# Weight jobs two tiles later, two batches gathered for both choices at once, unread products left out

**Profiler page.** One profiled execution on the slowest core, in us unless ns is written; L12 is line 12 of the kernel. 1 busy time (PEld: TensorE's weight loads), 2 busy tenths in 40 slices (PEclk: granted clock), 3 DMA queues, 4 the chain that ended last, 5 costly groups with the idle time before them and its releaser, 6 DMA issues. The chain is left out here.

```text
span 966.3 us, 17203 instructions
## 1 busy us (share of the span) xinstructions
PE 884.0 (91%) x5680; PEld 477.5 (49%) x5680; DVE 587.2 (61%) x1300; ACT 421.8 (44%) x642; POOL 340.4 (35%) x519
## 2 busy tenths in 40 slices
PE   5999999999999819999999999568889999999997
PEld 4566676676674414555545544323334444444443
DVE  1377788788787523334444422133599999998862
ACT  4223333334333203222233321313568888887853
POOL 1001212212212321111111110661479877666662
PEclk9999999999998869999999999979999999999999
DMA  9222232233231233444444421761312211000000
GB/s 319 83 69 89 79 100 91 78 100 90 79 99 47 88 103 105 126 128 130 127 125 131 132 88 54 142 94 16 45 23 47 45 35 24 24 13 14 23 23 34
DMA packets 63815, 78.77 MB, mean 82 GB/s; under 512 B 16169, under 2 KB 35241, under 8 KB 63729
## 3 DMA queue, kind: packets, MB, share of 16 engines
q1 hardware_dynamic: 54976, 59.01, 19.0%
q0 software_dynamic: 8752, 18.65, 10.2%
HBM read 58.45 MB, written 18.79 MB: 80 GB/s over the span
## 5 line engine op out<-in xcount | busy, mean ns | idle before, releaser
L982 PE MATMUL e_H<-W13T,e_xT 128*128 x312 | 141.9, 598 | 0.0
L955 POOL DMA_INDIRECT e_xg<-rows_in,e_ids x39 | 38.4, 985 | 197.2 <-PE e_X L975 189.2
L1595 DVE TRANSPOSE_TENSOR_REDUCE c_part<-c_S 128x64 f32<-128x2048 f32 x32 | 74.0, 2313 | 40.9 <-PE c_S L1342 40.9
L982 PEld LDWEIGHTS e_H<-W13T,e_xT 128*128 128x128 f32 x312 | 56.8, 192 | 57.2 <-issue 57.0
L1059 DVE SCALAR_TENSOR_TENSOR e_g<-e_H,e_ids,e_sg 128x256 f32<-128x256 f32 x39 | 18.9, 484 | 107.2 <-ACT e_sg L1018 104.7
L996 PE MATMUL e_Y<-W2T,e_gT 128*128 x156 | 75.2, 604 | 1.9 <-DVE e_y L1064 1.4
L1294 POOL TENSOR_TENSOR c_hg<-c_h,c_g 128x512 f32<-128x512 f32 (+1 forms) x48 | 60.5, 1261 | 15.3 <-DVE c_h L1661 15.2
L540 PE MATMUL a_F<-R 128*128 128x512 f32 x128 | 63.4, 641 | 1.9 <-DVE R L740 1.9
L1502 ACT ACTIVATE c_PT<-c_S 128x2048 f32<-128x2048 f32 x32 | 60.2, 1882 | 10.8 <-PE c_S L1353 10.8
L1018 ACT ACTIVATE e_sg<-e_H 128x256 f32<-128x256 f32 x39 | 14.9, 383 | 111.8 <-PE e_H L982 111.8
L734 DVE RECIPROCAL a_inv<-a_N 128x512 f32<-128x512 f32 x16 | 53.7, 3358 | 12.1 <-PE a_N L521 12.1
(11 more groups left out here) (235 smaller groups left out, 1828.9 us busy)
## 6 DMA issues: line engine op xcount, KB each, us to landing
a_wn<-in_L_ffn_W SPq DMA_DIRECT2D x48, 256.0 KB
slots_out<-e_y SPq DMA_DIRECT2D x39, 256.0 KB, 2.0
a_absn<-in_L_ffn_gate_w SPq DMA_DIRECT2D x16, 352.0 KB, 3.1
e_wst<-in_L_ffn_gate_w SPq DMA_DIRECT2D x22, 256.0 KB, 3.5
rows_in<-a_xn SPq DMA_DIRECT2D x16, 256.0 KB, 2.0
out<-CTX SPq DMA_DIRECT2D x16, 256.0 KB, 2.0
X<-in_x SPq DMA_DIRECT2D x1, 3584.0 KB, 19.2
a_absn<-in_L_ffn_down_w SPq DMA_DIRECT2D x16, 176.0 KB, 3.3
```

Of the source, the lines that this page charges most:

```text
L955: pool.indirect_dma_start(out=xg[:, b % 2, :], out_offset=None, in_=rows_in, in_offset=bass.IndirectOffsetOnAxis(ap=ids[:, b, 0:1].bitcast ...
L982: last = pe.matmul(HB[1 - p][:], xT[:, 1 - p, c, :], at(W13T, e, c), start=(c == 0), stop=(c == HC - 1))
L1595: dve.tensor_reduce(part[:, b % 2, :, s, :], S[:].rearrange("p (g n q) -> p g n q", g=4, q=SLOT), AX.X, ALU.max, apply_transpose=True).the ...
```

**Starting point.**

- measured time, median of 3: 968.03 us (966.87 to 968.84)
- profiled execution: 968.07 us, span 966.3 us
- TensorE products (PE): 884.0 us, 91% of the span
- VectorE (DVE): 587.2 us, 61%
- ScalarE (ACT): 421.8 us, 44%
- GpSimd (POOL): 340.4 us, 35%

**Computes.**

```python
x = x + _L0_xattn_ref(_layernorm(x), ctx_512, Wq, Wkv_expand, Wout)     # causal, 16 heads
x = x + _L0_ffn_ref(_layernorm(x), Wg, W1, W2, W3, bias)                # 8 experts, 2 per token
x = x + _L1_xattn_ref(_layernorm(x), ctx_512, ctx_512)                  # 32 query, 8 key heads
x = x + _L1_ffn_ref(_layernorm(x), gate_w, down_w, gate_norm_w, down_norm_w)
# experts:  g = silu(x @ W1.T) * (x @ W3.T) * weight_of_choice;  out = g @ W2.T
# L1 ffn:   weights rounded to -1, 0, 1 and rows of x and h to 8 bits, then
#           h = gate * sigmoid(gate) * up;  y = h @ down_w.T
```

**Change tried.** In the expert stage job n goes with tile n + 2 in place of tile n. The loads of jobs 0 and 1 are issued before the tiles, and tile b issues that of the job two ahead; CTX, until now loaded ahead of the first weight block, is loaded at tile 22. In the last stage the rows of both choices of batches 0 and 1 are gathered at once, without accumulation, into the tiles th and ga, which are not yet in use, and VectorE adds them to X. The other batches are gathered as before, but three rounds later than they were. Two memsets go from GpSimd to VectorE. The unread products are left out of the last rounds of stage 1 and of the whole last stage, but for one; those of the first rounds of stage 1 stay.

```diff
@@ -577,8 +577,6 @@
                 run(step, b, *args)
                 if 0 <= b < B and i < 4:
                     warm_up(N, 3)
-                if 0 <= b < B and i > B + 3:
-                    warm_up(S, 3)
...
@@ -861,6 +859,9 @@
...
+    JOBS_AT = 2
...
@@ -903,7 +904,8 @@
 
         def run(body):
             for b in range(NB):
-                body(b, b % 2, b // 2, "gate" if b < GATE_TILES else "down" if b < GATE_TILES + IC else None)
+                n = b - JOBS_AT
+                body(b, b % 2, b // 2, n if 0 <= n < GATE_TILES + IC else None)
...
@@ -919,21 +921,29 @@
                 row = sp.value_load(m["start"][0:1, i:i + 1], min_val=0, max_val=ZERO_ROW)
                 sp.dma_start(ids[:, i, :], table[bass.ds(row, P), :]).then_inc(ld_ids[i % 4], 16)
 
+            def load(n):
+                if n >= GATE_TILES + IC:
+                    return
+                need(sp, wq_r, n - 1)
+                if n < GATE_TILES:
+                    sp.dma_start(wst[:, n % 2, :], gate_w[n * P:(n + 1) * P, :]).then_inc(ld_wst[n % 2], 16)
+                else:
+                    k = n - GATE_TILES
+                    sp.dma_start(wst[:, n % 2, :].rearrange("p (t n) -> p t n", n=P),
+                                 down_w[:, k * P:(k + 1) * P].rearrange("(t p) n -> p t n", p=P)).then_inc(ld_wst[n % 2], 16)
+
             for i in range(4):
                 entries(i)
-            sp.dma_start(m["CTX"][:], ctx.rearrange("b p d -> p b d")).then_inc(ld_ctx, 16)
+            for n in range(2):
+                load(n)
 
             def body(b, p, j, job):
+                if b == GATE_TILES:
+                    sp.dma_start(m["CTX"][:], ctx.rearrange("b p d -> p b d")).then_inc(ld_ctx, 16)
                 if 4 <= b + 2 < SLOT_TILES:
                     entries(b + 2)
-                if job:
-                    need(sp, wq_r, b - 1)
-                    if job == "gate":
-                        sp.dma_start(wst[:, p, :], gate_w[bass.ds(b * P, P), :]).then_inc(ld_wst[p], 16)
-                    else:
-                        sp.dma_start(wst[:, p, :].rearrange("p (t n) -> p t n", n=P),
-                                     down_w[:, bass.ds((b - GATE_TILES) * P, P)].rearrange("(t p) n -> p t n", p=P)
-                                     ).then_inc(ld_wst[p], 16)
+                if job is not None:
+                    load(job + 2)
                 if stage(b, 3):
                     sp.wait_ge(y_e, b - 2)
                     sp.dma_start(slots_out[bass.ds((b - 3) * P, P), :], y[:, 1 - p, :]).then_inc(stored[1 - p], 16)
...
@@ -982,11 +992,11 @@
                         last = pe.matmul(HB[1 - p][:], xT[:, 1 - p, c, :], at(W13T, e, c), start=(c == 0),
                                          stop=(c == HC - 1))
                     last.then_inc(h_done, 1)
-                if job:
-                    pe.wait_ge(wq_done, b + 1)
-                    need(pe, wq_e, b)
+                if job is not None:
+                    pe.wait_ge(wq_done, job + 1)
+                    need(pe, wq_e, job)
                     for c in range(4):
-                        last = pe.transpose(WB[:, c * P:(c + 1) * P], wq[:, p, c * P:(c + 1) * P], identb[:])
...
@@ -1040,18 +1050,18 @@
                     then(dve.tensor_tensor(m["pos"][:, c, :], rows[:], m["row_in"][:, c, :], ALU.add))
 
             def body(b, p, j, job):
-                if job:
-                    k = 0 if job == "gate" else 1
-                    dve.wait_ge(ld_wst[p], 16 * (j + 1))
-                    need(dve, wq_done, b)
-
-                    dve.tensor_scalar(wr[:], wst[:, p, :], m["wscale"][:, k:k + 1], ROUND, ALU.mult,
+                if job is not None:
+                    k, q = 0 if job < GATE_TILES else 1, job % 2
+                    dve.wait_ge(ld_wst[q], 16 * (job // 2 + 1))
+                    need(dve, wq_done, job)
+
+                    dve.tensor_scalar(wr[:], wst[:, q, :], m["wscale"][:, k:k + 1], ROUND, ALU.mult,
                                       ALU.add).then_inc(wq_r, 1)
-                    dve.wait_ge(wq_r, b + 1)
-                    need(dve, wq_t, b - 1)
+                    dve.wait_ge(wq_r, job + 1)
+                    need(dve, wq_t, job - 1)
                     dve.tensor_scalar(wr[:], wr[:], -ROUND, 1.0, ALU.add, ALU.min).then_inc(wq_m, 1)
-                    dve.wait_ge(wq_m, b + 1)
-                    dve.tensor_scalar(wq[:, p, :], wr[:], -1.0, None, ALU.max).then_inc(wq_done, 1)
+                    dve.wait_ge(wq_m, job + 1)
+                    dve.tensor_scalar(wq[:, q, :], wr[:], -1.0, None, ALU.max).then_inc(wq_done, 1)
...
@@ -1237,6 +1249,13 @@
                                         in_offset=bass.IndirectOffsetOnAxis(ap=m["pos"][:, 0, b:b + 1], axis=0),
                                         compute_op=ALU.add).then_inc(got0[b % 4], 16)
 
+            def gather_both(b):
+
+                for c, room in enumerate((th, ga)):
+                    pool.indirect_dma_start(out=room[:, b * H:(b + 1) * H], out_offset=None, in_=slots_out,
+                                            in_offset=bass.IndirectOffsetOnAxis(ap=m["pos"][:, c, b:b + 1], axis=0)
+                                            ).then_inc((got0, got1)[c][b], 16)
+
...
@@ -1299,20 +1318,20 @@
                 pool.tensor_scalar(hg[:, b % 2, :], hg[:, b % 2, :], mh[:, b % KEEP:b % KEEP + 1], ROUND, ALU.mult,
                                    ALU.add).then_inc(hr_done, 1)
 
-            for b in range(AHEAD):
+            for b in range(AT_ONCE):
+                gather_both(b)
+            for b in range(AT_ONCE, AHEAD):
                 gather0(b)
-            pool.memset(xn[:, :, :, :, HD1:], 0.0).then_inc(padded, 1)
-            pool.memset(nround[:], -ROUND).then_inc(padded, 1)
-            for b in range(AHEAD):
+            for b in range(AT_ONCE, AHEAD):
                 gather1(b)
 
             for i in range(ROUNDS):
-                if i + 3 >= AHEAD:
-                    run(gather0, i + 3)
+                if i - 0 >= AHEAD:
+                    run(gather0, i - 0)
                 run(norm4, i - 7)
                 run(weigh_h, i - 9, 1)
-                if i + 1 >= AHEAD:
-                    run(gather1, i + 1)
...
@@ -1428,7 +1447,6 @@
                     last.then_inc(down_done, 1)
 
 
-            warm_up(GB, 24)
 
...
@@ -1438,39 +1456,29 @@
                 turn(S[:, (k % 4) * 512:(k % 4 + 1) * 512], [src[:, c * P:(c + 1) * P] for c in range(4)], ident
                      ).then_inc(kT_t, 1)
 
-            warm_up(GB, 20)
-
-            def go(step, b, *args):
-
-                run(step, b, *args)
-                if 0 <= b < B and i < 9:
-                    warm_up(GB, 3)
-                if 0 <= b < B and i > B + 7:
-                    warm_up(S, 3)
-
             for i in range(ROUNDS):
-                go(gate, i - 10, 1)
-                go(outputs_t, i - 8, 0)
-                go(down, i - 12, 0)
...
+                run(gate, i - 10, 1)
+                run(outputs_t, i - 8, 0)
+                run(down, i - 12, 0)
...
@@ -1580,9 +1588,12 @@
...
+            dve.memset(xn[:, :, :, :, HD1:], 0.0).then_inc(padded, 1)
+            dve.memset(nround[:], -ROUND).then_inc(padded, 1)
 
             def stats_3(b):
-                dve.wait_ge(got1[b % 4], 16 * (b // 4 + 1))
+                if b >= AT_ONCE:
...
@@ -1691,6 +1702,14 @@
                 dve.scalar_tensor_tensor(xo[:, b % 2, :], UB[:], dqd[:, b % KEEP:b % KEEP + 1], X[:, b, :], ALU.mult,
                                          ALU.add).then_inc(out_done, 1)
 
+            for b in range(AT_ONCE):
+                dve.wait_ge(got0[b], 16)
+                dve.wait_ge(got1[b], 16)
+                step.then(dve.tensor_tensor(th[:, b * H:(b + 1) * H], th[:, b * H:(b + 1) * H], ga[:, b * H:(b + 1) * H],
+                                            ALU.add))
+                step.then(dve.tensor_tensor(X[:, b, :], X[:, b, :], th[:, b * H:(b + 1) * H], ALU.add))
+                stats_3(b)
+
             for i in range(ROUNDS):
...
@@ -1702,7 +1721,8 @@
                 run(outs, i - 10)
                 run(gated, i - 8, 1)
                 run(stats_4, i - 6)
-                run(stats_3, i - 2)
+                if i - 2 >= AT_ONCE:
```

More of the change, by code:

```diff
@@ L863, in experts @@
     NB = SLOT_TILES + 2
+    JOBS_AT = 2
+    assert GATE_TILES + IC + JOBS_AT <= NB
     with ExitStack() as stack:
@@ L984, in body @@
                     last.then_inc(h_done, 1)
-                if job:
-                    pe.wait_ge(wq_done, b + 1)
-                    need(pe, wq_e, b)
+                if job is not None:
+                    pe.wait_ge(wq_done, job + 1)
+                    need(pe, wq_e, job)
                     for c in range(4):
-                        last = pe.transpose(WB[:, c * P:(c + 1) * P], wq[:, p, c * P:(c + 1) * P], identb[:])
+                        last = pe.transpose(WB[:, c * P:(c + 1) * P], wq[:, job % 2, c * P:(c + 1) * P], identb[:])
```

(69 more changed lines are left out.)

**Predicted.** Three serial stretches were taken to bound the kernel where the change acts, with TensorE busy almost without a gap between them. Gains of 5.5 + 2 + 9.5 + 3 + 3 = 23 us from 968.0 gave 945 us, range 935 to 955.

**After the run.** Faster: a run takes 1.5% less time than it did.

The changed kernel takes 954.05 us (median of 4, 948.02 to 955.18) against 967.58 us before: the medians lie 13.5 us apart. The ratio over all the runs is 0.9848, with a 95% interval of 0.9811 to 0.9885, which corresponds to 14.7 us. The profiled execution is the fastest of them, 948.02 us with a span of 946.2 us and a mean granted clock of 0.946. The others, for which there is a clock but no trace, had 0.936 to 0.940 and took 953.35 to 955.18 us. What the trace shows is therefore the best case of the change.

What follows compares the result with a forecast made beforehand.

Steps and rivals of the forecast that it cites:

- The expert stage: Start of the expert stage: e_H starts 6 us earlier without jobs in the first two tiles, 0.5 us taken back; gain 5.5 us.
- The end of stage 1: End of stage 1: dummy products stand in front of the last rank product, several such groups between the last steps; gain 2 us.
- The gathers: Start of the last stage: two plain gathers at once and fewer ahead of c_rs put normalised batch 0 near 624; gain 9.5 us.
- The early rounds: First attention steps of the last stage: without the dummies between them another 3 us go; called uncertain because of the clock.
- strongest way to the other side: Early attention rounds and last 26 us: clock stays at 0.50, products take 25 us more, time about 970 us.
- The last rounds: End, 940 to 966 us: half of TensorE's 20.21 us busy time is dummies in the chain; gain 3 us without them.
- The fear that the vector engines would set the pace: End of the kernel: without dummies the vector engines set the pace and the clock may fall, so 3 us is counted.

**Why the prediction was right in its direction and wrong in one term.**

**The outcome.** 945 us was forecast, with 935 to 955 as the range, and 954.05 us measured: faster, at the edge of the range, with 13.5 us of gain for 23 forecast. The main cause of the gain is the new order and form of the gathers at the start of the last stage: the kernel before with that part of the change alone took 958.06 us, where the kernel before took 970.16 us on the same chip, a ratio of 0.9851, as much as the whole change (0.9848). The main cause of what is missing is TensorE's clock in the rounds behind it: the changed kernel with the unread products at the start of the last stage put back took 946.03 us, a ratio of 0.9753, some 9 us less. That the time still fell into the range is in part luck: one term had the wrong sign, and the last rounds gave 2 to 3 us more than forecast, while the range was met by 0.95 us.

**The expert stage, 5.5 us forecast.** The reason was right: the first tile no longer waits for a weight load queued behind that of CTX. The size was 3.9 us. The first expert product came 4.75 us earlier behind the first turned tile, as it now waits for the gather of the second tile (TensorE idles 1.77 us for it), and some 0.8 us was lost again in the stage; two jobs went to tiles that had none, which may be the reason, but no run separates it. The kernel before with the jobs moved and nothing else gave a ratio of 0.9948, with the stage 3.7 us shorter.

**The end of stage 1, 2 us forecast.** The first expert tile came 3.1 us earlier in the profiled pair. In the eight kernels traced (before, changed, and six with parts of the change made or put back) this point lies at 355.6 to 357.4 us with the unread products of that place and at 352.3 to 356.6 without, so about 2.5 us on the mean, with a scatter as large.

**The gathers, 9.5 us forecast.** Right in mechanism and nearly in size: the first normalised batch came 10.6 us sooner after the expert stage in the profiled pair, and 10.5 us sooner with the gathers alone changed. Counted along batch 0 it has two terms. Its mean and variance stand 9.2 us behind the first gather, and stood 14.1 us behind it when the second gather went out only after 8.3 us: 4.9 us. And the factor made from them, which is computed on GpSimd, started 10.45 us after they were there, behind twelve gathers in GpSimd's list, and now starts 4.71 us after, behind seven: 5.7 us. By these rows it was the list that bound, and rows that arrive earlier alone would have met the same list. No run has the plain gathers without the new order, or the order without them. The forecast counted two more gathers ahead of the factor; there are three, and one of them has GpSimd wait 3.72 us for another to land.

**The early rounds, 3 us of gain forecast: the step that failed.** It was argued that the unread products stand between the first attention steps, so that leaving them out shortens the chain. They do stand there, but they also keep the clock. In the 60 us behind the first normalised batch, four traced kernels with unread products between the steps (the kernel before, as it is, with only the jobs and with only the gathers changed, and the changed kernel with its early ones put back) were granted 0.89 to 0.94 of full speed. The four without them (the changed kernel, as it is, with only those ahead of the rounds and with only those of the last rounds put back, and the kernel before with only the unread products left out) were granted 0.56 to 0.62. At the lower of the two levels (1.2 GHz for 2.4) a set of eight score products takes 2.09 us where it takes 1.14, and since scores, maxima and exponentials take turns on one set of PSUM banks, the slower products lengthen the turn; that they do so by as much as the unread ones had is argued from the kernel's order and the sums of the rows. From the first normalised batch to the ninth exponential the four kernels with them took 83.05 to 86.56 us, the four without 85.63 to 90.70: a mean of 84.9 against 88.2, a loss of 3.3 us where a gain of 3 was forecast. The two groups overlap, and the changed kernel's own trace, of its fastest execution, is the 85.63; the two others without them that share its early gathers have 89.64 and 90.70. That its slower executions are of this kind would fit the 9 us, but none of them was traced. The forecast named this risk (a clock that stays at 0.50) as its strongest way to the other side but kept it out of the sum. It took the clock of 0.50 from 625 to 640 us as one that held even with the products, but up to 634.55 us TensorE had been idle for 14.72 us, so that it ran none there; from 640 to 655 us, with them, the clock was 0.93.

This agrees with the Trainium skill, page "TensorE: Matmul & The Clock Gate", section "What's actually happening", which says that "the default state is throttled, and activity releases the throttle". In the rows: after 8.00 us of idle time in the changed kernel, and 4.53 us with the early products back, the first eight score products took 2.09 us in both; the third such set took 2.09 us without the products and 1.14 us with them.

**The last rounds, 3 us forecast.** The outputs from batch 9 to batch 15 take 70.2 to 71.7 us in the four traced kernels with unread products there and 65.1 to 65.5 us in the four without: 5 to 6 us. In time, the changed kernel with those of the last rounds put back has a ratio of 0.9893 for 0.9848, or 4.4 us, with intervals that overlap. The fear that the vector engines would set the pace was too strong, since the products stood in the chain without a gap. The clock did fall, to 0.72 in the last 13 us, and 1.5 us of the gain went there: batch 14's output was 21.6 us earlier than before, batch 15's 20.2. The products left out are not shown as the reason: the changed kernel with those of the last rounds put back, at 0.87, took the same 9.98 us between these two outputs, and so did the kernel before with only the gathers changed; only the kernel before itself, at 1.00, took 8.53, and the seven others 9.31 to 10.24.

**What does not add up.** The ratios of the three parts, 0.9948 for the jobs, 0.9851 for the gathers and 0.9978 for the unread products, multiply to 0.978, about 7 us below the measured 0.9848; the intervals of the four numbers together come close to that. One piece is seen in the trace: the full rounds of the changed kernel took 2.5 us more, with TensorE waiting for the row minima's small transfer. The waits of TensorE in the changed kernel, 755 to 807 us, in total us, times, longest:

```profile
PE c_S L1372 <- DMA c_qT<-c_low: 2.0, 3, 0.8
```

The later gathers are not its cause: the kernel with the gathers alone has them too and took 173.82 us for these rounds, 0.2 more than before, while that with only the unread products left out has none of them and took 174.45. Nor is it the three parts together: with the 44 products ahead of the rounds put back, the changed kernel shows no such wait and took 173.70. The rest lies in executions that have no trace, at a mean clock of 0.936 to 0.940 where the traced one had 0.946, and is open.

**What to carry to other kernels.**

Before taking out products that nobody reads, look at each place apart. Where TensorE is busy anyway and they stand in the chain without gaps, as in the last rounds here, they are a plain cost (5 to 6 us); where the real work leaves TensorE gaps in a pipeline that is filling, they kept the clock up, and having them was worth some 9 us by the ratios. Half the clock makes a busy share look healthy: TensorE was busy 44.37 of 60 us there. A change that bundles such places should be split before its time is judged. And at a stage's start, count what stands ahead of the first useful item in the list of the engine that issues: the factor of the first batch stood 10.45 us behind its inputs, and fewer gathers ahead of it together with two plain gathers in place of accumulates gave 10.5 us. It still stands 4.71 us behind them.

**What the runs showed that was not expected.**

- A TensorE that looks busy can be mostly at the lower clock. In the changed kernel it was busy 12.85 of 15 us between 645 and 660 us, with a granted clock of 0.62; with the early products back, 14.65 us and 1.00.
- Forty-four unread products ahead of the rounds were worth nothing for the clock of the rounds: it was 1.00 up to 615 us and 0.50 from 630 to 645, after a wait of 5.3 us and then short steps. That kernel still had a ratio of 0.9793 against 0.9848 without them, with intervals that overlap.
- An accumulating gather costs more than a plain one on the issuing engine too: 1.5 to 1.7 us of GpSimd against 0.95 us for most plain ones, in the changed kernel's start of the last stage.
